# Expert weights in four row blocks of 32 partitions, and the matmuls that spread them issued in pairs

## The chip, the cores and the metric

The kernel runs on one core of one Trainium2 chip. The metric is the device time of one launch in microseconds (us), the median of three runs. A core has TensorE (PE, with its weight loads shown apart as PEld), VectorE (DVE), ScalarE (ACT), GpSimd (POOL) and the queue engine SyncE (SP).

## The reference, cut to what matters

The program is a two-layer block over 2 x 512 tokens of width 128: cross attention, a mixture of eight experts with expert-chosen tokens, a second cross attention, and a second mixture of experts. The change touches the last stage alone. There, 1024 tokens are routed to 4 of 32 experts of width 64; a shared expert of width 128 is added:

```
logits  = tokens @ router_weight.T;  scores = sigmoid(logits)
# keep the 2 best of 4 groups of 8 experts, of those the 4 best experts
topk_w  = 2.5 * scores[topk] / (sum(scores[topk]) + 1e-20)
out    += sum over experts e:  topk_w[e] * down_w[e] @ (silu(gate_w[e] @ t) * (up_w[e] @ t))
out    += shared_down @ (silu(shared_gate @ t) * (shared_up @ t))
```

Every expert is computed for every token, and the weight of an expert that was not chosen is zero.

## The kernel before, in words

**Tiling of the last stage.** Tokens lie in two halves (b = 0, 1) of 512 columns. Two experts make one chunk of 128 hidden rows, so there are 16 chunks and, as number 16 (`CH`), the shared expert: 17 chunks (`CHS`) for each half and 34 in all, numbered n = 0 to 33. For each chunk TensorE issues:

- `gate_up(n)`: three matmuls for gate and three for up (high and low parts, L1058 to L1060), 128 rows by 512 columns each, into PSUM banks n % 2 and 2 + n % 2. The three for up wait for the product `mul_up(n-2)`.
- `spread(n)`: one matmul (L1084) that copies each token's weight of the two experts to the 64 hidden rows of each, into bank 4 + m % 2 (m numbers the chunks without the shared one). It waits for `hw_ready` to reach m - 1, that is for `mul_w` number m - 2, which read the same bank.
- `down_mm(n)`: three matmuls (L1095, L1096, L1098), summed in bank 6; the third waits for the low part.

The other engines: ScalarE takes silu of gate (L719) and rounds the weighted hidden value to its high part (`hidden_hi`, L710). VectorE multiplies by up (`mul_up`, L1483) and by the spread weights (`mul_w`, L1496). GpSimd makes the low part (L524), and from chunk 29 on VectorE does (`low_last`, L1501).

**Order.** Every engine runs a fixed program of steps n = 0 to 38. The list `weigh[n]` says which chunks are weighted in step n: chunk n - 6 from step 6 on, and two chunks in each even step from 24 on. TensorE's step is `gate_up(n)`, then `spread(m)` for the chunks in `weigh[n]`, then `down_mm` for those in `weigh[n-2]`. VectorE's step is `mul_w` for the chunks in `weigh[n]`, `mul_up(n)`, `low_last` for late chunks, and, at the ends of steps 8, 10, 12 and 14, one of the four parts of the routing of the second half (`route_groups`, `route_mask`, `route_top`, `route_weights`, L1424 to L1475).

**The weights.** `route_weights` splits each weight into three bf16 parts in `wp` (token partitions; part-major, 3 x 32 columns). `weights(b)` transposes `wp` in four matmuls (L1051), ScalarE copies the result to `wT`, 96 partitions by 1024 tokens. The stationary operand of the spread is `esel`, 96 x 2048, ones where the row's expert is the column's; GpSimd builds it from the identity in three copies (`spread_rows`, L458) during the softmax stage.

Of the kernel before, what the change touches and what calls it, by code (L numbers as in the profile page):

```python
# [5 lines left out]
ALU = mybir.AluOpType  # L6
ACT = mybir.ActivationFunctionType
X = mybir.AxisListType.X
F32 = mybir.dt.float32
BF16 = mybir.dt.bfloat16  # L10
# [3 lines left out]
P = 128  # L14
B = 2
T = 8
TB = T // B
N = T * P
# [16 lines left out]
E1, I1 = 32, 64  # L35
NG, GE = 4, 8
CH = E1 * I1 // P
CHS = CH + 1
# [11 lines left out]
def block_kernel(nc, x, ctx, ctx_t, cols, f_pair, f_head, row, w_kv, wq_t, w_out, w1, w2, b2, l1w, gate, up, down,  # L50
                 out):
    es = ExitStack()
    with es:
        def sb(name, shape, dt=F32):
            return es.enter_context(nc.sbuf_tensor(name, shape, dt))

        def sem(name):
            return es.enter_context(nc.semaphore(name))
# [3 lines left out]
        def bank(b, a=0, n=512, p=P):  # L62
            return ps[0:p, b, a:a + n]

        def bank16(b):
            return ps[:, b, :].bitcast(BF16)
# [11 lines left out]
        ident = sb("ident", [P, P])  # L78
        ident16 = sb("ident16", [P, P], BF16)
# [4 lines left out]
        pair_sel = sb("pair_sel", [2, P])  # L84
        digit_i = sb("digit_i", [P, NM], I32)
        digits = sb("digits", [P, SEARCH, NM], I32)
        esel = sb("esel", [3 * E1, CH * P], BF16)
        earlier = sb("earlier", [P, NG, NG])
        scan_keep = sb("scan_keep", [P, TB, E1])

# [81 lines left out]
        r1 = sb("r1", [P, TB, E1])  # L172
        r2 = sb("r2", [P, TB, E1])
        r3 = sb("r3", [P, TB, E1])
        n4 = sb("n4", [P, 2, TB])
        wp = sb("wp", [P, TB, 3, E1], BF16)
        wT = sb("wT", [3 * E1, N], BF16)
        W = TB * P


# [41 lines left out]
        weigh, chunk = [], 0  # L222
# [4 lines left out]
            chunk += many  # L227
        weigh += [[], []]

        BACK = next(step for step in range(len(weigh)) if CH in weigh[step]) + 2  # L230

        def hidden(n):

# [13 lines left out]
        consts_ready = sem("consts_ready")  # L247
# [35 lines left out]
        nrm_done = sem("nrm_done")  # L283
# [38 lines left out]
        zqhi_ready = sem("zqhi_ready")  # L322
        zqlo_ready = sem("zqlo_ready")
        ident16_ready = sem("ident16_ready")
        esel_ready = sem("esel_ready")
        dnhi_ready = sem("dnhi_ready")
        dnlo_ready = sem("dnlo_ready")
# [15 lines left out]
        wp_ready = sem("wp_ready")  # L343
# [50 lines left out]
        def _(pool):  # L394
# [7 lines left out]
            g = nc.gpsimd  # L402
# [11 lines left out]
            g.memset(ones16[:], 1.0).then_inc(consts_ready, 1)  # L414
            g.memset(vmain, 0.0).then_inc(vzero, 1)

            pool.wait_ge(ctx_stats, 1)
            link(g.tensor_scalar(rstdc[:], mvc[:, :, 1], EPS, None, ALU.add))
            g.tensor_tensor(rstdc[:], rstdc[:], neghalf[0:J, 0:B], ALU.pow).then_inc(ctx_rstd, 1)
# [31 lines left out]
                r = slice(512 * b, 512 * b + 512)  # L451
                g.tensor_tensor(zq_lo[:, r], zT[:, r], zq_hi[:, r].bitcast(F32), ALU.subtract).then_inc(zqlo_ready, 1)

            def spread_rows(part):

                r = slice(part * E1, (part + 1) * E1)
                pool.wait_ge(nrm_done, part + 3)
                g.tensor_copy(esel[r, :].rearrange("p (e k) -> p e k", e=E1),  # L458
                              ident[r, r].unsqueeze(2).broadcast_to([E1, E1, I1])).then_inc(esel_ready, 1)
                pool.wait_ge(esel_ready, part + 1)  # L460

            def down_low(half):

# [7 lines left out]
            for i in range(T):  # L471
                s = i % 2
                pool.wait_ge(rc_ready, i + 1)
                pool.wait_ge(exp_done, 2 * i + 2)
                if i >= 2:
                    pool.wait_ge(t_done, 3 * (i - 1))
                for j0, nj, at in ((0, JM, 0), (JM, JR, H * JM)):
                    ins = g.tensor_tensor(pn[:, s, at:at + H * nj].rearrange("p (h j) -> p h j", h=H),  # L478
                                          pe_[:, s, :, j0:j0 + nj],
                                          rc1[:, s].unsqueeze(2).broadcast_to([P, H, nj]), ALU.mult)  # L480
                ins.then_inc(nrm_done, 1)
                if i == 1:
                    low_parts(1)
                if 2 <= i < 5:
                    spread_rows(i - 2)
                if 5 <= i < 7:
                    down_low(i - 5)
                if i == T - 2:
                    ln(0, TB, 2).then_inc(ln_rstd, 1)
# [14 lines left out]
            for j, (whole, hi, lo) in enumerate(((gs, gate_hi, gate_lo), (us, up_hi, up_lo))):  # L504
                pool.wait_ge(split_hi, j + 1)
                for q in range(CUT):
                    r = slice(CHS * P // CUT * q, CHS * P // CUT * (q + 1))
                    ins = g.tensor_tensor(lo[:, r], whole[:, r], hi[:, r].bitcast(F32), ALU.subtract)
# [6 lines left out]
            for b in range(B):  # L515
                pool.wait_ge(zhi_ready, b + 1)
                r = slice(512 * b, 512 * b + 512)
# [11 lines left out]
        def _(act):  # L529
            a = nc.scalar  # L530
# [7 lines left out]
            for k in range(3):  # L538
                act.wait_ge(m_done, 2 * k + 1)
                nh = min(3, 8 - 3 * k)  # L540
                for b in range(B):
                    src = bank(3 + k, 0, nh * BJ).rearrange("p (h b j) -> p h b j", h=nh, b=B)
                    ins = a.activation(M[:, b, 6 * k:6 * k + 2 * nh:2, :], src[:, :, b, :], ACT.Copy)
# [20 lines left out]
            for k in range(4):  # L564
                act.wait_ge(vrem_ready, k + 1)
                for h2 in range(2):
                    r = slice(DH * h2, DH * h2 + DH)
# [128 lines left out]

            def weights_copy(b):
                act.wait_ge(wt_done, b + 1)
                a.activation(wT[:, 512 * b:512 * b + 512], bank16(7)[0:3 * E1, 512:1024], ACT.Copy)\
                 .then_inc(wT_ready, 1)  # L700

            def hidden_hi(n):
# [22 lines left out]
        def _(pe):  # L725
# [316 lines left out]
                    ins = mm(bank(7 - 2 * b, E1 * t, E1), zT[:, P * q:P * q + P], rwT, start=True, stop=True)  # L1042
                ins.then_inc(rl_done, 1)
            pe.wait_ge(gate_split, 2)
            pe.wait_ge(esel_ready, 3)

            def weights(b):
                pe.wait_ge(sig_ready, 2)
                pe.wait_ge(wp_ready, b + 1)
                for t in range(TB):  # L1050
                    ins = tr(bank16(7)[0:3 * E1, 512 + P * t:512 + P * t + P],  # L1051
                             wp[:, t].rearrange("p a e -> p (a e)"), ident16[:])
                ins.then_inc(wt_done, 1)

            def by_parts(to, hi, lo, c, b):

                w, r = slice(P * c, P * c + P), slice(512 * b, 512 * b + 512)
                mm(to, hi[:, w], z_hi[:, r], start=True, stop=False)  # L1058
                mm(to, hi[:, w], z_lo[:, r], start=False, stop=False)  # L1059
                return mm(to, lo[:, w], z_hi[:, r], start=False, stop=True)  # L1060
# [14 lines left out]
            def spread(n):  # L1075

                b, c = divmod(n, CHS)
                if c == CH:
                    return
                m = CH * b + c  # L1080
                if m >= 2:
                    pe.wait_ge(hw_ready, m - 1)
                pe.wait_ge(wT_ready, b + 1)
                mm(bank(4 + m % 2), esel[:, P * c:P * c + P], wT[:, 512 * b:512 * b + 512], start=True, stop=True)\  # L1084
                    .then_inc(wb_done, 1)

            def down_mm(n):
                b, c = divmod(n, CHS)
                if n == 0:
                    pe.wait_ge(dnlo_ready, 2)  # L1090
                if c == 0 and b == 1:
                    pe.wait_ge(yT_ready, 1)
                w, k = slice(P * c, P * c + P), n % 3
                pe.wait_ge(hwhi_ready, n + 1)
                mm(bank(6), dn_lo[:, w], hw_hi[:, k, :], start=(c == 0), stop=False)  # L1095
                mm(bank(6), dn_hi[:, w], hw_hi[:, k, :], start=False, stop=False)  # L1096
                wait_lo(pe, n)
                mm(bank(6), dn_hi[:, w], hw_lo[:, k, :], start=False, stop=(c == CH)).then_inc(dn_done, 1)  # L1098
# [9 lines left out]
            for n in range(len(weigh)):  # L1108
                if n == SECOND:
                    weights(1)  # L1110
                if n < B * CHS:
                    gate_up(n)
                if n == LEAD - 1:
                    weights(0)
                for m in weigh[n]:
                    spread(m)
                for m in weigh[n - 2] if n > 1 else []:
                    down_mm(m)
                if n == BACK + 1:
                    turn_back(0)  # L1120
# [5 lines left out]
        def _(dve):  # L1126
# [3 lines left out]
            def link(ins):  # L1130
                steps[0] += 1
                ins.then_inc(dve_step, 1)
                dve.wait_ge(dve_step, steps[0])
# [9 lines left out]
            def norm(t0, t1, r):  # L1143
                for t in range(t0, t1):
                    v.tensor_scalar(z[:, t, :], xs[:, t, :], mv[:, t, 0:1], r[:, t:t + 1], ALU.subtract, ALU.mult)\
                     .then_inc(z_ready, 1)

            dve.wait_ge(ld["ctx"], 16)
            for b in range(B):
                ins = v.bn_stats(stc[:, b, :], c_nat[:, b, :])  # L1150
# [310 lines left out]
            def route_weights(b):  # L1461

                link(v.tensor_tensor(r3[:], r3[:], sc[:, b], ALU.mult))
                link(v.tensor_reduce(n4[:, 0, :], r3[:], X, ALU.add))
                link(v.tensor_scalar(n4[:, 0, :], n4[:, 0, :], 1e-20, None, ALU.add))
                link(v.reciprocal(n4[:, 1, :], n4[:, 0, :]))
                link(v.scalar_tensor_tensor(out=r3[:], in0=r3[:], scalar=2.5,
                                            in1=n4[:, 1, :].unsqueeze(2).broadcast_to([P, TB, E1]),
                                            op0=ALU.mult, op1=ALU.mult))
                if b == 1:  # L1470
                    dve.wait_ge(wt_done, 1)
                link(v.tensor_copy(wp[:, :, 0, :], r3[:]))
                link(v.tensor_tensor(r1[:], r3[:], wp[:, :, 0, :], ALU.subtract))
                link(v.tensor_copy(wp[:, :, 1, :], r1[:]))
                v.tensor_tensor(wp[:, :, 2, :], r1[:], wp[:, :, 1, :], ALU.subtract).then_inc(wp_ready, 1)  # L1475

            def mul_up(n):

# [109 lines left out]
```

## Time and profile before

| what | value |
|---|---|
| median of three runs | 268.47 us (268.38 to 270.29) |
| the profiled execution's own time | 268.98 us |
| its span in the trace | 267.3 us |
| PE busy | 241.0 us (90%) |
| DVE busy | 189.0 us (71%) |
| ACT busy | 114.6 us (43%) |
| POOL busy | 108.9 us (41%) |
| spread matmuls (L1084) | 32, 391 ns each in the median |
| last stage, first `gate_up` to the end of the span | about 177 to 267.3 us |

A matmul's record lasts longer than the time by which it moves the next one on: they are pipelined. The granted clock of TensorE is at full speed (2.4 GHz) in all of the 40 slices of the span.

### The profile page before, as it was taken

To read this page: it belongs to the slowest core of one execution; us is meant where nothing else is said; L and a number is where in the kernel's file an instruction comes from. 1 tells how busy PE (TensorE), PEld (TensorE's weight loads), DVE (VectorE), ACT (ScalarE), POOL (GpSimd) and SP (SyncE) were. 2 spreads that over 40 slices of the span, in tenths; PEclk is the share of its full clock that TensorE was granted. 3 is DMA by queue.
4 is the path that set the end of the run, shared out by engine and by line. 5 is a ranking of instruction groups with operands and counts; after the bars stand their busy time and mean duration, and the time that the engine had idled before them with its cause. 6 is when DMAs were issued, how large, how long until landed. Compare 5 with 4: busy or idle time off the path is not lost. (4 is left out here: it accounts for less than half of the span.)

```text
span 267.3 us, 4557 instructions
## 1 busy us (share of the span) xinstructions
PE 241.0 (90%) x1648; PEld 175.7 (66%) x1648; DVE 189.0 (71%) x570; ACT 114.6 (43%) x210; POOL 108.9 (41%) x117
## 2 busy tenths in 40 slices
PE   4899999999998666999899999797999889999984
PEld 1684777777786223466799856474676567777763
DVE  1798677778876788890445585869699985475674
ACT  2048554474442810054833303272544445545550
POOL 6351739867761000209700030330155345575620
PEclk9999999999999999999999999999999999999999
DMA  6608052000006900000000000000000000001001
GB/s 206 214 16 280 0 223 113 0 0 4 1 2 235 391 5 0 0 2 2 1 2 0 2 0 2 1 0 0 2 0 1 1 0 2 0 0 39 2 0 39
DMA packets 5342, 11.98 MB, mean 45 GB/s; under 512 B 559, under 2 KB 4169, under 8 KB 4681
## 3 DMA queue, kind: packets, MB, share of 16 engines
q1 hardware_dynamic: 5029, 10.65, 11.5%
q10 hardware_dynamic: 292, 1.05, 1.1%
q8 instruction: 13, 0.21, 0.3%
q14 instruction: 8, 0.07, 0.1%
HBM read 11.16 MB, written 0.52 MB: 44 GB/s over the span
## 5 line engine op out<-in xcount | busy, mean ns | idle before, releaser
L524 POOL TENSOR_TENSOR hw_lo<-region,hw_hi 128x512 fp32r<-128x512 f32 x29 | 37.2, 1295 | 40.4 <-ACT hw_hi L710 40.4
L719 ACT ACTIVATE region<-ps 128x512 f32<-128x512 f32 x34 | 20.3, 599 | 35.2 <-PE ps L1060 28.7
L1496 DVE TENSOR_TENSOR region<-region,ps 128x512 f32<-128x512 f32 x32 | 21.5, 686 | 17.7 <-PE ps L1084 9.8
L732 PE MATMUL ps<-ones 128*128 128x512 bf16 x113 | 29.0, 394 | 3.1 <-POOL ones L414 3.1
L478 POOL TENSOR_TENSOR region<-region,rc 128x1024 f32<-128x1024 f32 (+1 forms) x16 | 19.4, 1235 | 12.2 <-DVE rc L1247 12.1
L1483 DVE TENSOR_TENSOR region<-region,ps 128x512 f32<-128x512 f32 x34 | 23.0, 681 | 1.4 <-PE ps L1060 1.3
L710 ACT ACTIVATE hw_hi<-region 128x512 fp32r<-128x512 f32 x34 | 20.7, 624 | 6.7 <-DVE region L1496 5.5
L862 PE MATMUL ps<-U,region 128*128 128x128 f32 (+1 forms) x160 | 19.9, 279 | 0.2 <-ACT region L597 0.2
L862 PEld LDWEIGHTS ps<-U,region 128*128 128x128 f32 (+1 forms) x160 | 18.5, 191 | 1.3 <-issue 0.4
L732 PEld LDWEIGHTS ps<-ones 128*128 128x128 bf16 x113 | 10.3, 100 | 12.5 <-POOL ones L414 3.1
L1095 PE MATMUL ps<-hw_hi,dn_lo 128*128 128x512 f32 x34 | 18.2, 537 | 0.0
L425 POOL TENSOR_SCALAR veps<-mv 128x4 f32<-128x4 f32 (+2 forms) x7 | 1.6, 233 | 40.5 <-DVE mv L1140 36.0
L597 ACT ACTIVATE region<-ps 128x512 f32<-128x512 f32 x16 | 8.7, 595 | 21.5 <-PE ps L848 21.5
L1058 PE MATMUL ps<-z_hi,up_hi 128*128 128x512 f32 x34 | 13.9, 409 | 4.4 <-DVE region L1483 4.4
L1235 DVE TENSOR_REDUCE mx<-ps 128x12 f32<-128x924 f32 (+1 forms) x16 | 12.6, 787 | 5.3 <-PE ps L832 5.3
L649 ACT ACTIVATE region<-ps 128x1024 bf16<-128x1024 bf16 x8 | 8.3, 1034 | 18.8 <-PE ps L934 18.8
L1098 PE MATMUL ps<-hw_lo,dn_hi 128*128 128x512 f32 x34 | 13.6, 399 | 0.9 <-DVE hw_lo L1501 0.9
L663 ACT ACTIVATE wk<-ps,cl 128x128 f32<-128x128 f32 x32 | 9.3, 384 | 11.3 <-PE ps L961 11.3
L1058 PE MATMUL ps<-z_hi,gate_hi 128*128 128x512 f32 x34 | 14.1, 413 | 0.0
L1096 PE MATMUL ps<-hw_hi,dn_hi 128*128 128x512 f32 x34 | 13.4, 394 | 0.0
L1060 PE MATMUL ps<-z_hi,gate_lo 128*128 128x512 f32 x34 | 13.3, 391 | 0.0
L1060 PE MATMUL ps<-z_hi,up_lo 128*128 128x512 f32 x34 | 13.3, 391 | 0.0
(254 smaller groups left out, 580.3 us busy)
## 6 DMA issues: line engine op xcount, KB each, us to landing
w1s<-in_w_dram SPq DMA_DIRECT2D x1, 2048.0 KB, 8.3
w2s<-in_w_dram SPq DMA_DIRECT2D x1, 2048.0 KB, 12.8
dn<-in_down_dram SPq DMA_DIRECT2D x1, 1088.0 KB, 7.4
gs<-in_gate_dram SPq DMA_DIRECT2D x1, 1088.0 KB, 5.1
us<-in_up_dram SPq DMA_DIRECT2D x1, 1088.0 KB, 7.4
wk<-in_w_kv_dram ACTq DMA_DIRECT2D x1, 512.0 KB, 4.7
wqT<-in_wq_t_dram SPq DMA_DIRECT2D x1, 512.0 KB, 7.0
xs<-in_x_dram ACTq DMA_DIRECT2D x1, 512.0 KB, 6.6
```

The costliest lines, as they stand in the source:

```text
L478: ins = g.tensor_tensor(pn[:, s, at:at + H * nj].rearrange("p (h j) -> p h j", h=H), pe_[:, s, :, j0:j0 + nj], rc1[:, s].unsqueeze(2).broa ...
L524: g.tensor_tensor(hw_lo[:, n % 3, :], hidden(n), hw_hi[:, n % 3, :].bitcast(F32), ALU.subtract)\
L710: a.activation(hw_hi[:, n % 3, :], hidden(n), ACT.Copy).then_inc(hwhi_ready, 1)
L719: a.activation(sg[:, n % 2, :], bank(n % 2), ACT.Silu).then_inc(sg_ready, 1)
L732: mm(bank(b), ones16[:], ones16[:].unsqueeze(1).broadcast_to([P, 4, P]), start=True, stop=True)
L862: ins = mm(bank(6 + s, 0, P), pT[0:r, s, c, :], U[0:r, b, c, :], start=(c == 0), stop=(c == NC - 1))
L1058: mm(to, hi[:, w], z_hi[:, r], start=True, stop=False)
L1060: return mm(to, lo[:, w], z_hi[:, r], start=False, stop=True)
L1095: mm(bank(6), dn_lo[:, w], hw_hi[:, k, :], start=(c == 0), stop=False)
L1098: mm(bank(6), dn_hi[:, w], hw_lo[:, k, :], start=False, stop=(c == CH)).then_inc(dn_done, 1)
L1483: v.tensor_tensor(hu[:, n % NHU, :], sg[:, n % 2, :], bank(2 + n % 2), ALU.mult).then_inc(hu_ready, 1)
L1496: v.tensor_tensor(hw[:, m % NHW, :], hu[:, n % NHU, :], bank(4 + m % 2), ALU.mult).then_inc(hw_ready, 1)
```

## The change

Nothing is computed otherwise. `wp` and `wT` are laid out in four blocks of 32 partitions, one for each group of 8 experts; a block holds its 8 experts' three bf16 parts in 24 partitions and 8 zeros, which GpSimd writes once at the start. `esel` becomes 128 x 512: a row has ones where the row's number modulo 8 is the column's expert, built in one copy from a small tensor `mod8` that VectorE reduces from the identity. Chunk c takes its two experts from block c % 4 (`held(c)` gives the place of its weights). A spread matmul now contracts 24 rows of one block instead of 96. The list `spreads` replaces `weigh` in TensorE's step: the spreads of chunks c and c + 1, c even, are issued one right behind the other in the step in which the first was issued before: steps 6, 8, 10, 12, 14, 16, 18, 20 for the first half and 23, 24, 26, 27, 28, 30, 31, 32 for the second. The waits in `spread` have the same form.

```
-        esel = sb("esel", [3 * E1, CH * P], BF16)
+        mod8 = sb("mod8", [P, GE])
+        esel = sb("esel", [P, GE * I1], BF16)
-        wp = sb("wp", [P, TB, 3, E1], BF16)
-        wT = sb("wT", [3 * E1, N], BF16)
+        wp = sb("wp", [P, TB, NG, 4, GE], BF16)
+        wT = sb("wT", [P, N], BF16)
...
+        spreads, told = [[] for _ in weigh], set()
+        for step, ms in enumerate(weigh):
+            for n in ms:
+                pair = [n, n + 1] if n % CHS + 1 < CH and (n + 1) // CHS == n // CHS else [n]
+                for j in pair:
+                    if j % CHS != CH and j not in told and (n % CHS) % 2 == 0:
+                        told.add(j)
+                        spreads[step].append(j)
+        def held(c):
+            return c if c == CH else c % NG * (CH // NG) + c // NG
...
+            g.memset(wp[:, :, :, 3, :], 0.0).then_inc(wpad_ready, 1)
...
-            def spread_rows(part):
-                r = slice(part * E1, (part + 1) * E1)
-                pool.wait_ge(nrm_done, part + 3)
-                g.tensor_copy(esel[r, :].rearrange("p (e k) -> p e k", e=E1),
-                              ident[r, r].unsqueeze(2).broadcast_to([E1, E1, I1])).then_inc(esel_ready, 1)
-                pool.wait_ge(esel_ready, part + 1)
+            def spread_rows():
+                pool.wait_ge(mod8_ready, 1)
+                g.tensor_copy(esel[:].rearrange("p (e k) -> p e k", e=GE),
+                              mod8[:].unsqueeze(2).broadcast_to([P, GE, I1])).then_inc(esel_ready, 1)
...
-                if 2 <= i < 5:
-                    spread_rows(i - 2)
+                if i == 2:
+                    spread_rows()
...
-                a.activation(wT[:, 512 * b:512 * b + 512], bank16(7)[0:3 * E1, 512:1024], ACT.Copy)\
+                a.activation(wT[:, 512 * b:512 * b + 512], bank16(7)[:, 512:1024], ACT.Copy)\
...
-                    ins = tr(bank16(7)[0:3 * E1, 512 + P * t:512 + P * t + P],
-                             wp[:, t].rearrange("p a e -> p (a e)"), ident16[:])
+                    ins = tr(bank16(7)[:, 512 + P * t:512 + P * t + P],
+                             wp[:, t].rearrange("p g a e -> p (g a e)"), ident16[:])
...
-                mm(bank(4 + m % 2), esel[:, P * c:P * c + P], wT[:, 512 * b:512 * b + 512], start=True, stop=True)\
+                r, at = slice(32 * (c % NG), 32 * (c % NG) + 3 * GE), P * (c // NG)
+                mm(bank(4 + m % 2), esel[r, at:at + P], wT[r, 512 * b:512 * b + 512], start=True, stop=True)\
                     .then_inc(wb_done, 1)
...
-                for m in weigh[n]:
+                for m in spreads[n]:
                     spread(m)
...
+            dve.wait_ge(consts_ready, 1)
+            v.tensor_reduce(mod8[:], ident[:].rearrange("p (k e) -> p e k", e=GE), X, ALU.add).then_inc(mod8_ready, 1)
...
-                link(v.tensor_copy(wp[:, :, 0, :], r3[:]))
-                link(v.tensor_tensor(r1[:], r3[:], wp[:, :, 0, :], ALU.subtract))
-                link(v.tensor_copy(wp[:, :, 1, :], r1[:]))
-                v.tensor_tensor(wp[:, :, 2, :], r1[:], wp[:, :, 1, :], ALU.subtract).then_inc(wp_ready, 1)
+                split = lambda a: a[:].rearrange("p t (g e) -> p t g e", g=NG)
+                link(v.tensor_copy(wp[:, :, :, 0, :], split(r3)))
+                link(v.tensor_tensor(split(r1), split(r3), wp[:, :, :, 0, :], ALU.subtract))
+                link(v.tensor_copy(wp[:, :, :, 1, :], split(r1)))
+                v.tensor_tensor(wp[:, :, :, 2, :], split(r1), wp[:, :, :, 1, :], ALU.subtract).then_inc(wp_ready, 1)
```

## Rows read from the trace of the kernel before

**Rows 1.** The page, busy time, share of the span, instructions of each engine.

```profile
PE 241.0 (90%) x1648; PEld 175.7 (66%) x1648; DVE 189.0 (71%) x570; ACT 114.6 (43%) x210; POOL 108.9 (41%) x117
```

**Rows 2.** Busy time by stretch: length, PE, PEld, DVE, ACT, POOL, clock, DMA.

```profile
197.90:216.10 18.20, 16.27 (x69) 11.13 (x68) 17.52 (x42) 7.89 (x14) 7.71 (x6) 1.00 0.00 1
216.10:259.30 43.20, 43.20 (x193) 32.11 (x193) 26.67 (x43) 22.29 (x42) 25.61 (x20) 1.00 0.03 7
```

**Rows 3.** Waits, 176 to 268 us: us in total, times, longest.

```profile
DVE region L1496 <- PE ps L1084: 9.8, 10, 1.6
...
PE ps L1058 <- DVE region L1483: 4.4, 6, 1.6
```

**Rows 4.** Chain of waits, 252 to 256 us: start, length, work.

```profile
252.70 0.23 PE ps L1084
252.94 0.24 PE ps L1095
...
255.00 0.45 PE ps L1084 x2
```

**Rows 5.** Timeline of PE, 60.6 to 62.1 us: start, length, instruction.

```profile
60.69 0.38 PE L830 MATMUL ps<-M_lo,zq_hi 128*128 128x462 f32 x1
60.90 0.37 PE L831 MATMUL ps<-M_hi,zq_lo 128*128 128x462 f32 x1
61.21 0.37 PE L832 MATMUL ps<-crow,ones 3*128 3x462 bf16 x1
61.51 0.47 PE L829 MATMUL ps<-M_hi,zq_hi 128*128 128x462 f32 x1
61.82 0.38 PE L830 MATMUL ps<-M_lo,zq_hi 128*128 128x462 f32 x1
```

**Rows 6.** The 3-row matmuls of line 832: shortest, median, longest in ns.

```profile
L832 PE MATMUL ps<-crow,ones x24: 303/368/371, 21.5 to 70.7; 3*128 3x462 bf16 x16, 3*128 3x308 bf16 x8
```

**Rows 7.** Timeline of PE, 13.5 to 20 us: matmuls of 64 and 128 rows.

```profile
13.98 2.74 PE L771 MATMUL ps<-kT,wqT 64*128 64x154 f32 x32
...
16.64 1.31 PE L785 MATMUL ps<-xnT,wv 128*128 128x154 f32 x8
```

**Rows 8.** Timeline, 201.7 to 217.5 us: steps 12 to 17 of PE, VectorE beside them.

```profile
202.50 0.39 PE L1084 MATMUL ps<-wT,esel 96*128 96x512 bf16 x1
...
203.10 0.69 DVE L1496 TENSOR_TENSOR region<-region,ps 128x512 f32<-128x512 f32 x1
...
206.00 1.22 DVE L1451 TENSOR_TENSOR r<-sf,top 128x128 f32<-128x128 f32 x1
...
207.15 0.28 DVE L1452 TENSOR_TENSOR r<-sf,top 128x128 f32<-128x128 f32 x1
...
213.59 0.39 PE L1084 MATMUL ps<-wT,esel 96*128 96x512 bf16 x1
...
214.76 0.68 DVE L1496 TENSOR_TENSOR region<-region,ps 128x512 f32<-128x512 f32 x1
...
216.09 0.50 PE L1058 MATMUL ps<-z_hi,up_hi 128*128 128x512 f32 x1 [0.72 <-DVE region L1483]
```

**Rows 9.** Timeline, 257 to 263.2 us: the tail.

```profile
257.13 0.68 DVE L1501 TENSOR_TENSOR hw_lo<-region,hw_hi 128x512 fp32r<-128x512 f32 x1
...
258.52 0.69 DVE L1496 TENSOR_TENSOR region<-region,ps 128x512 f32<-128x512 f32 x1 [0.71 <-PE ps L1084]
259.13 0.68 DVE L1483 TENSOR_TENSOR region<-region,ps 128x512 f32<-128x512 f32 x1
...
260.46 0.50 PE L1098 MATMUL ps<-hw_lo,dn_hi 128*128 128x512 f32 x1 [0.88 <-DVE hw_lo L1501]
```

**Rows 10.** Timeline of POOL: a wait at the start, a copy to esel, the product after it.

```profile
6.14 0.23 POOL L418 TENSOR_SCALAR rstdc<-mvc 77x2 f32<-77x2 f32 x1 [1.34 <-DVE mvc L1153]
...
46.34 1.88 POOL L458 CAST esel<-ident 32x2048 bf16<-32x2048 f32 x1
49.08 2.43 POOL L478 TENSOR_TENSOR region<-region,rc 128x1024 f32<-128x1024 f32 x2 [0.86 <-DVE rc L1247]
```

More of the change, by code:

```diff
@@ L228, in block_kernel @@
         weigh += [[], []]
+        spreads, told = [[] for _ in weigh], set()
[6 more added lines that the diff above has]
+                        spreads[step].append(j)
+        assert sorted(told) == [n for n in range(B * CHS) if n % CHS != CH]
         BACK = next(step for step in range(len(weigh)) if CH in weigh[step]) + 2
+        def held(c):
+            return c if c == CH else c % NG * (CH // NG) + c // NG
         def hidden(n):
@@ L324, in block_kernel @@
         ident16_ready = sem("ident16_ready")
+        mod8_ready = sem("mod8_ready")
+        wpad_ready = sem("wpad_ready")
         esel_ready = sem("esel_ready")
@@ L1044, in _ @@
             pe.wait_ge(gate_split, 2)
-            pe.wait_ge(esel_ready, 3)
+            pe.wait_ge(esel_ready, 1)
             def weights(b):
@@ L1049, in weights @@
                 pe.wait_ge(wp_ready, b + 1)
+                pe.wait_ge(wpad_ready, 1)
                 for t in range(TB):
-                    ins = tr(bank16(7)[0:3 * E1, 512 + P * t:512 + P * t + P],
-                             wp[:, t].rearrange("p a e -> p (a e)"), ident16[:])
+                    ins = tr(bank16(7)[:, 512 + P * t:512 + P * t + P],
+                             wp[:, t].rearrange("p g a e -> p (g a e)"), ident16[:])
                 ins.then_inc(wt_done, 1)
             def by_parts(to, hi, lo, c, b):
-                w, r = slice(P * c, P * c + P), slice(512 * b, 512 * b + 512)
+                w, r = slice(P * held(c), P * held(c) + P), slice(512 * b, 512 * b + 512)
                 mm(to, hi[:, w], z_hi[:, r], start=True, stop=False)
@@ L1092, in down_mm @@
                     pe.wait_ge(yT_ready, 1)
-                w, k = slice(P * c, P * c + P), n % 3
+                w, k = slice(P * held(c), P * held(c) + P), n % 3
                 pe.wait_ge(hwhi_ready, n + 1)
```

## The prediction

> **What bounds the kernel now.** I read the page's busy times first, and see that TensorE is busy nine tenths of the span [rows 1]. That is an average, so I cut the last stage into stretches [rows 2]. From 216.1 to 259.3 us PE is busy for all of 43.2 us, and what TensorE no longer does there is saved. From 197.9 to 216.1 us VectorE is busy for 17.52 of 18.20 us: it carries the routing of the second half between its products and sets the pace, and PE's work saved there is only waited for. The waits say the same: PE's up matmuls waited 4.4 us in six places for mul_up; VectorE waited 9.8 us for spreads, which costs nothing where PE is the bound [rows 3]. The clock is full in both stretches and plays no part.
>
> **What a spread costs now.** The chain of waits is one PE matmul after another, 0.23 us each. An isolated spread adds its 0.23 us and makes the next 0.24: I take 0.24 us. Two in a row add 0.45 us [rows 4]. The last stage has 22 isolated ones and 5 doubles, the doubles in steps 24, 26, 28, 30 and 32.
>
> **What a pair costs after.** The second spread of a pair uses other rows of the array. That such matmuls overlap, the trace shows: 32 matmuls of 64 rows, from two halves of the array, took 2.74 us, while 8 of 128 rows and the same 154 columns took 1.31 us [rows 7]. That is 0.086 us for one of 64 rows and 0.164 us for one of 128. But no 24-row matmul stands there, and the nearest rows speak of a price. The 3-row matmul of line 832 ends 0.31 us after the full-row one before it (61.27 to 61.58), and the next full-row one ends 0.40 us after that (to 61.98), while full-row ones end 0.20 us (before) and 0.22 us (after) behind one another [rows 5]; I take 0.21. So going into a narrow matmul costs 0.10 us and coming out 0.19, 0.29 us together; line 832 has 24 of them, all with the same length of record [rows 6]. The 96-row spread shows no such thing [rows 4]. I take the 3-row rows for the 24-row spreads, since both fit in one block of 32 rows. A pair then costs 0.23 + 0.10 for the first, 0.02 for the second in its shadow, 0.19 on the way out: 0.54 us. Bounds: 0.25 us if nothing is paid at the edges, 0.75 us if it is paid and the second does not overlap.
>
> The Trainium skill (TensorEngine Tiling (Array Packing), Key Properties) has the rule behind it: changing the tiling mode, not just the tile, drains the engine. It gives no price; with the measured one it turns a saving of 0.23 us a pair into a loss of 0.06, and without it the first bound would hold.
>
> **Pairs where PE is the bound.** After step 17 ten pairs stand where there were 20 spreads, 10 isolated and 5 doubles: 10 x 0.54 = 5.40 against 10 x 0.24 + 5 x 0.45 = 4.65 us. That is +0.75 us (bounds -2.15 and +2.85).
>
> **A wait moved forward.** The second spread of a pair needs mul_w two chunks back, as before, but is asked for one step earlier. In steps 10, 12, 14 and 16 that mul_w stands on VectorE behind a part of the routing. Step 12: PE comes to its spreads at 202.50 us, and mul_w(5), which spread(7) needs, runs from 203.10 to 203.79 us. Step 16: PE comes at 213.59, mul_w(9) runs from 214.76 to 215.44 us [rows 8]. Behind the waiting spread are queued the three down matmuls and the next three gate matmuls, which wait for nothing and fill the gap today. PE stands idle today as well, but later, at the up matmuls (the last of these waits ends at 216.09 us), and the routing's end sets both, so the loss is not summed over the four places: the last one counts. After: spread(11) starts at 215.50, then 0.23 for itself, 0.19 on the way out, 0.69 for down, 0.69 for gate; the up matmuls of step 17 start at 217.30 where they started at 216.09. Their restart costs 0.11 today (a record of 0.50 instead of 0.39), which the short weight load of the spread mostly avoids: +1.10 us. Spread(11) itself is then done, -0.24. Sum +0.86 us. Unknown is where VectorE's routing ends. It is slowed when a POOL product runs beside it: line 1451 took 1.22 us, its twin 1452 took 0.28 [rows 8]. POOL's products move with the down matmuls, so one hit more or less is open: plus or minus 0.9.
>
> In steps 24, 28 and 32 the second spread needs the mul_w that opens VectorE's same step. By the spacing of 0.61 us between VectorE's products (258.52 to 259.13) [rows 9] it ends about when PE arrives: I put +0.1 us in all. Pairs of steps 6 to 14 fall where VectorE is the bound: nothing, their cover being the waits of the stretch to 216.1 us.
>
> **The tail.** Spread(32) moves from step 33 to 32. Today mul_w(32) starts at 258.52 us after VectorE waited 0.71 us for it; mul_up(33) and the low part of chunk 30 follow, and PE waits 0.88 us for that, until 260.46 [rows 9]. After, mul_w(32) follows the low part begun at 257.13 directly: 257.73, mul_up(33) 258.33, the low part 258.93 to 259.61, PE goes on at 259.66. That is 0.80 us sooner, of which the spread's 0.24 is counted above: -0.56 us.
>
> **The rest costs nothing.** Two of three esel copies (1.88 us each) go and the third is shorter; POOL waits for VectorE behind the first of them for 0.86 us anyway [rows 10], so no engine gains. The memset of padding runs in the 1.34 us that POOL waits at the start; mod8 is one short VectorE reduce while it waits for its first load. Without these covers each would cost a few tenths of a us. Transposes, the wT copy and the splits of wp keep their count and length.
>
> **Sum.** +0.75 + 0.86 + 0.10 - 0.56 = +1.15 us. The profiled execution took 268.98 us, of which 267.3 is span, so it would take 270.1. It lies 0.5 us above the median; against the median of 268.47 I forecast 269.6 us.
>
> **Rivals.**
>
> 1. *Nothing is paid at the edges, and the pair overlaps.* For it: the 64-row matmuls come through twice as fast [rows 7]. Against: 24 matmuls of 3 rows [rows 5, 6]. Pairs: -2.15; the moved wait 0.86 - 0.19 = +0.67; PE arrives earlier in steps 24, 28 and 32 and waits there some 0.25 us each, +0.7; tail -0.56. Sum -1.3: 267.1 us. The Trainium skill (TensorE: Matmul & The Clock Gate, Measured speedup vs the span model) is on this side: it lets packed matmuls start 4 ns apart and knows no edges. Chance 0.20.
> 2. *The pair is serial and pays the edges* (the other side). The second spread has a wait of its own; if its weights are not loaded during the first, each pair costs 0.75 us: +2.85 + 0.86 + 0.1 - 0.56 = +3.2, 271.7 us. It decides once a pair costs over 0.69 us; then the whole passes 1%. Against it: the 64-row matmuls overlap across waits too. Chance 0.10.
> 3. *VectorE's routing ends later*, by one more hit of a POOL product: +0.9 on the forecast, 270.5 us. Chance 0.12. One hit fewer gives 268.7 us, chance 0.10.
> 4. *The forecast's mechanism*, 269.0 to 270.2 us: chance 0.48.
>
> The range reaches from rival 1 to short of rival 2: 266.9 to 271.1 us. A change of this kernel's time under 1% (2.7 us) can't be told from none. Faster than 265.8 us would need the pairs at 0.25 us and none of the new waits: 0.05. Slower than 271.15 us is rival 2 and the end of 3: 0.12. Within 1%: 0.83.
>
> **What would show it.** In the chain of waits a pair should take 0.77 us from the end of the last up matmul to the end of the first down matmul, with the two spreads starting about 0.02 us apart. A wait of PE for line 1496 should stand ahead of the second spread near 203, 209 and 215 us. The last third down matmul's wait for a low part should shrink from 0.88 to about 0.2 us. The forecast fails if the ends around a pair lie as close as around a 96-row spread, or if no wait shows at the second spreads.

## The result and the profile after

The changed kernel takes 271.38 us in the median (271.26 to 272.83, four runs), the kernel before 268.71 us beside it: a ratio of 1.0103, with a 95% interval of 1.007 to 1.0136. It is 2.7 us slower. The profiled execution took 271.30 us with a span of 269.6, against 268.98 and 267.3. The forecast was 269.6 us with a range to 271.1, so the time lies outside. The ratios here leave out slow executions and are no quotient of two medians, so the two can differ by some tenths of a per cent. The line of the page, for [rows 1]:

```profile
PE 242.9 (90%) x1648; PEld 175.4 (65%) x1648; DVE 190.5 (71%) x571; ACT 114.3 (42%) x210; POOL 104.0 (39%) x116
```

The shares are as before. PE is busy for 1.9 us and VectorE for 1.5 us more, which doesn't say where 2.3 us went. The same two stretches as in [rows 2], and the waits of [rows 3]; lines 1084, 1496, 1058, 1483, 1095 and 1098 of before are now 1102, 1517, 1075, 1504, 1113 and 1116 (each experiment has its own numbers, so its rows are read by the tiles):

```profile
198.10:218.30 20.20, 17.34 (x69) 11.86 (x69) 19.48 (x45) 7.81 (x14) 8.88 (x7) 1.00 0.00 1
218.30:261.20 42.90, 42.90 (x189) 30.71 (x188) 25.75 (x40) 21.06 (x39) 24.50 (x20) 1.00 0.02 7
```

```profile
DVE region L1517 <- PE ps L1102: 13.2, 10, 2.0
...
PEld ps L1102 <- DVE region L1517: 4.4, 5, 1.4
```

The first stretch, where VectorE sets the pace, grew from 18.2 to 20.2 us, and TensorE now waits with its spreads (line 1102; the row is that of their weight loads) for mul_w (line 1517).

**A pair.** PE's timeline around spreads 12 and 13, in which two instructions of one line stand in one row:

```profile
220.82 0.39 PE L1077 MATMUL ps<-z_hi,up_lo 128*128 128x512 f32 x1
221.14 0.39 PE L1102 MATMUL ps<-wT,esel 24*128 24x512 bf16 x2
221.46 0.50 PE L1113 MATMUL ps<-hw_hi,dn_lo 128*128 128x512 f32 x1
221.80 0.40 PE L1114 MATMUL ps<-hw_hi,dn_hi 128*128 128x512 f32 x1
```

Two spreads take hardly longer together (0.39 us) than one does alone. But the first ends 0.32 us after the up matmul (221.21 to 221.53) and the down matmul 0.43 us behind the pair (221.96), where neighbours end 0.23 us apart. These are the edges of [rows 5], here with 24 rows.

**Step 16 and 17**, for [rows 8]:

```profile
213.58 1.29 POOL L540 TENSOR_TENSOR hw_lo<-region,hw_hi 128x512 fp32r<-128x512 f32 x1 [1.21 <-ACT hw_hi L726]
213.61 1.34 DVE L1493 CAST wp<-r 128x128 bf16<-128x128 f32 x1
...
215.02 0.38 PE L1102 MATMUL ps<-wT,esel 24*128 24x512 bf16 x1
...
215.78 0.68 DVE L1517 TENSOR_TENSOR region<-region,ps 128x512 f32<-128x512 f32 x1
...
216.52 0.39 PE L1102 MATMUL ps<-wT,esel 24*128 24x512 bf16 x1 [1.12 <-DVE region L1517]
216.83 0.50 PE L1113 MATMUL ps<-hw_hi,dn_lo 128*128 128x512 f32 x1
...
218.32 0.39 PE L1075 MATMUL ps<-z_hi,up_hi 128*128 128x512 f32 x1
```

The second spread waits 1.12 us for mul_w(9), and everything queued behind it with it. And the cast of `wp` in VectorE's routing lasts 1.34 us, to 0.08 us past the end of the GpSimd product beside it; the next cast, alone, takes 0.23.

Each of the four routing parts holds one operation that is lengthened by over 0.6 us in this way, in the kernel before as well (in three parts the first operation is lengthened too, by up to 0.2 us). The rows before (the third is line 1451 in [rows 8]) and the first three after:

```profile
196.71 0.93 DVE L1429 TENSOR_TENSOR sum<-best 128x16 f32<-128x16 f32 x1
...
200.91 1.37 DVE L1439 TENSOR_TENSOR gg<-gg 128x64 f32<-128x64 f32 x1
...
212.31 0.82 DVE L1465 TENSOR_SCALAR n<-n 128x4 f32<-128x4 f32 x1
```

```profile
196.86 1.25 DVE L1449 TENSOR_TENSOR sum<-best 128x16 f32<-128x16 f32 x1
...
202.11 1.42 DVE L1462 TENSOR_TENSOR sf<-sf,gm 128x128 f32<-128x128 f32 x1
...
207.64 1.31 DVE L1477 TENSOR_TENSOR r<-r,n 128x128 f32<-128x128 f32 x1
```

Where no product runs beside them these operations take 0.17 to 0.29 us. So the long hits cost 0.74, 1.15, 0.93 and 0.65 us before, and 1.06, 1.13, 1.02 and 1.11 after: four in either kernel, but 0.85 us longer in all.

**The tail**, for [rows 9]:

```profile
260.50 0.69 DVE L1517 TENSOR_TENSOR region<-region,ps 128x512 f32<-128x512 f32 x1
...
261.44 0.69 DVE L1504 TENSOR_TENSOR region<-region,ps 128x512 f32<-128x512 f32 x1 [0.25 <-PE ps L1077]
...
262.78 0.50 PE L1116 MATMUL ps<-hw_lo,dn_hi 128*128 128x512 f32 x1 [0.20 <-DVE hw_lo L1522]
```

PE's wait for the low part of chunk 30 shrank from 0.88 to 0.20 us.

**Where the time went.** I cut each trace at five events: the start of the first mul_w (a), the end of mul_w(9), the last behind the routing (b), the end of the first of the three up matmuls of step 17 (c) and of step 33 (d), and the end of the third down matmul of chunk 30 (e). The end is that of SyncE's last drain, 0.2 us before the end of the span. Each number is a difference of two such times, in us; "parts" is the sum of the four routing parts of steps 8 to 14, each from the start of its mul_up, less the 0.60 us that a product takes, to the next mul_w.

| kernel | to a | a to b | b to c | c to d | d to e | e to end | a to end | parts |
|---|---|---|---|---|---|---|---|---|
| before | 190.56 | 24.88 | 1.15 | 41.15 | 3.22 | 6.08 | 76.48 | 12.56 |
| after | 190.78 | 25.68 | 2.25 | 42.16 | 2.40 | 6.08 | 78.57 | 13.33 |
| narrow_single | 190.46 | 25.64 | 1.15 | 44.39 | 3.31 | 6.04 | 80.53 | 12.74 |
| order_only | 189.94 | 25.19 | 2.06 | 41.15 | 2.41 | 6.06 | 76.87 | 12.91 |
| pairs_late_only | 193.83 | 24.74 | 1.16 | 42.74 | 2.41 | 6.08 | 77.13 | 12.39 |
| tail_only | 191.96 | 24.89 | 1.15 | 41.52 | 2.41 | 6.07 | 76.04 | 12.57 |
| same_block | 190.71 | 24.84 | 2.26 | 43.83 | 2.40 | 6.04 | 79.37 | 11.02 |
| rows_64 | 193.73 | 25.68 | 2.26 | 42.08 | 2.40 | 6.06 | 78.48 | 13.31 |
| short_pool_old | 190.10 | 21.80 | 1.35 | 41.09 | 3.22 | 6.04 | 73.50 | 9.46 |
| short_pool_new | 191.10 | 22.64 | 2.27 | 42.23 | 2.41 | 6.06 | 75.61 | 9.69 |
| cut4_old | 191.79 | 23.32 | 1.15 | 41.59 | 3.22 | 6.08 | 75.36 | 10.74 |
| cut4_tail | 192.25 | 23.32 | 1.15 | 41.96 | 2.41 | 6.08 | 74.92 | 10.74 |
| cut4_new | 189.81 | 23.38 | 2.26 | 42.17 | 2.41 | 6.07 | 76.29 | 10.80 |

The first column moves by up to 4 us from execution to execution, whatever the kernel. Where it is high, TensorE's granted clock fell for a while before the last stage; that scatter is also in the medians, so differences under 1 us are read from "a to end". These are from one profiled execution each, but kernels with the same orders agree closely (a to b 25.68 in the changed kernel and rows_64, 24.88 and 24.89 before and in tail_only). The row of the page of pairs_late_only:

```profile
PEclk9999999999997799999999997999999999999999
```

### The profile page after: what moved, and what is told of

Same layout as the page of the kernel before. It is cut to its first block, busy times and chain, and to the rows that moved or that the text cites. A ratio compares the mean times of both kernels' runs of the same rounds, so it can differ in the third digit from the quotient of the medians.

```text
span 269.6 us, 4554 instructions
## 1 busy us (share of the span) xinstructions
PE 242.9 (90%) x1648; PEld 175.4 (65%) x1648; DVE 190.5 (71%) x571; ACT 114.3 (42%) x210; POOL 104.0 (39%) x116
## 4 chain that ended last, share of the span: by engine, by line
PE 65%; DVE 26%; issue 3%; POOL 2%; DMA 2%; ACT 1%; DVEq 0%
PE ps L878 5%; PE ps L1075 4%; PE ps L957 4%; PE ps L996 4%; PE ps L1076 4%; PE ps L1077 4%; PE ps L748 3%; PE ps L1113 3%; DVE z L1163 3%; PE ps L1116 3%; PE ps L987 2%; PE ps L848 2%; DVE cmp L1345 2%; PE ps L1114 2%; PE ps L977 2%
## 5 line engine op out<-in xcount | busy, mean ns | idle before, releaser
L1113 PE MATMUL ps<-hw_hi,dn_lo 128*128 128x512 f32 x34 | 15.1, 443 | 0.0
L1116 PE MATMUL ps<-hw_lo,dn_hi 128*128 128x512 f32 x34 | 13.5, 396 | 0.2 <-DVE hw_lo L1522 0.2
L1266 DVE TENSOR_REDUCE sm<-region 128x16 f32<-128x1232 f32 x8 | 11.4, 1431 | 2.7 <-ACT region L604 2.3
L1076 PE MATMUL ps<-z_lo,gate_hi 128*128 128x512 f32 x34 | 13.3, 392 | 0.0
```

## The experiments

My theory after the result had four terms: narrow matmuls pay for their edges; the wait moved forward holds TensorE up at the end of the routing; the routing itself ends later, because one more long GpSimd product falls beside an operation of it; the tail gains. Rivals: all of the loss is in the narrow matmuls, or all in the order; or the new layout of `wp` makes the routing slower. (The rows above put the third term right: there is no long hit more, the four are longer.)

### narrow_single: the new layout in the old order

```
-                for m in spreads[n]:
+                for m in weigh[n]:
                     spread(m)
```

> The changed kernel with the spreads issued in the old steps, one by one as before (22 alone, 5 doubles), all of 24 rows. Theory (a narrow matmul pays its edges, 0.10 us going in and 0.21 coming out): from step 17 on, 21 spreads in 11 places alone and 5 doubles, so 16 places x 0.31 us = +5.0, less the overlap in the doubles (5 x 0.21 = 1.0), so about +4.0 against the kernel before; the second half of the routing ends as before give or take one hit of a POOL product; no tail gain. About 272.7 us, slower than the changed kernel by 1.3 us. Rival (the edges come only with a pair, or the loss is all in the order of the spreads): as the kernel before, 268.7 us.

273.82 us (ratio 1.016, 1.0105 to 1.0215). From a to the end it takes 4.05 us more than before. The size is as forecast, its make-up is not: 3.24 us lie in c to d and 0.76 in a to b. Between c and d stand 10 of the 11 isolated spreads and the 5 doubles; the eleventh, of step 33, falls into PE's wait of the tail (d to e +0.09). Of the 0.76 us, 0.58 have come before the first part of the routing starts (mul_up of step 8 starts 4.42 us behind a, 3.84 before): there VectorE waits for the spreads, and their edges count. The four parts show only 0.18. An isolated one:

```profile
219.92 0.39 PE L1077 MATMUL ps<-z_hi,up_lo 128*128 128x512 f32 x1
220.24 0.38 PE L1102 MATMUL ps<-wT,esel 24*128 24x512 bf16 x1
220.55 0.50 PE L1113 MATMUL ps<-hw_hi,dn_lo 128*128 128x512 f32 x1
```

The ends lie at 220.31, 220.62 and 221.05 us. It costs 0.31 + 0.43 - 0.23 = 0.51 us against 0.24 for one of 96 rows, as much as a whole pair. The rival falls: the edges come with the narrow matmul and not with the pair.

### order_only: the old layout in the new order

```
+        # the list `spreads` of the change
...
-                for m in weigh[n]:
+                for m in spreads[n]:
                     spread(m)
```

> The kernel before (96-row spreads, its layout) with the changed kernel's order of the spreads. Theory: the moved wait costs as in the changed kernel (+0.9 us and the later end of the routing, up to +0.8), each pair 0.45 us instead of 0.53 (the ten last pairs against the old spreads: -0.15), the tail -0.6. About +0.9 us, 269.6 us. Rival (the order costs nothing, the loss is all in the narrow matmuls): pairs -0.15 and tail -0.6, 268.0 us.

269.12 us (ratio 1.0024, 0.9989 to 1.006); by the cuts 0.39 us more than before. The moved wait is there (b to c 2.06 instead of 1.15, +0.91) and so is the tail (-0.81). The end of the routing moved by 0.31, not 0.8. So the order costs something that the tail nearly gives back, and the rest of the changed kernel's loss needs the narrow matmuls. PE and VectorE at step 16:

```profile
213.53 0.39 PE L1094 MATMUL ps<-wT,esel 96*128 96x512 bf16 x1
...
214.45 0.68 DVE L1506 TENSOR_TENSOR region<-region,ps 128x512 f32<-128x512 f32 x1
...
215.19 0.39 PE L1094 MATMUL ps<-wT,esel 96*128 96x512 bf16 x1 [1.26 <-DVE region L1506]
215.23 0.58 PE L1105 MATMUL ps<-hw_hi,dn_lo 128*128 128x512 f32 x1
```

The spread waits as in the changed kernel, but the down matmul behind it ends at 215.81, 0.23 us after it.

### pairs_late_only: no pairs while VectorE does the routing

```
             for n in ms:
+                if 4 <= n <= 11:
+                    told.add(n)
+                    spreads[step].append(n)
+                    continue
```

> The changed kernel with its pairs, except that the eight spreads of steps 10 to 17 go one by one in the old steps (24 rows each). Theory: no wait for line 1517 ahead of a second spread in the routing; PE's edges (0.31 us each) fall into time in which PE waits for VectorE, except for the last (step 17, +0.3 us). The moved wait (+0.9) and the extra hits of POOL products (+0.8) go: pairs +0.8, step 17 +0.3, tail -0.6, start +0.2, so +0.7: 269.4 us, 2 us faster than the changed kernel. Rival (the routing ends later whatever the order is, because wp has another layout): only 0.9 us faster, 270.5 us.

269.85 us (ratio 1.0055, 1.0013 to 1.0096), 0.65 us more than before by the cuts, where +0.7 was forecast with 0.2 of it before a. (c to d grew by 1.59 and not by 1.1: the single narrow spread of step 17, put at 0.3, costs 0.51 there.) Both b-terms went: a to b is 24.74 and b to c 1.16. The rival that the layout of `wp` makes the routing late falls, for the layout is the new one here and the four parts take 12.39 us against 12.56 before. What stays is the price of narrow matmuls, in c to d.

### tail_only: the old kernel with its last spreads moved

```
+        spreads = [list(ms) for ms in weigh]
+        spreads[31], spreads[32], spreads[33] = [29, 30], [31, 32], []
...
-                for m in weigh[n]:
+                for m in spreads[n]:
```

> The kernel before with only the spreads of the last steps moved: chunk 30 from step 32 to 31, 31 stays, 32 from step 33 to 32. Theory: mul_w(32) follows the low part without its wait of 0.71 us, PE's wait for the low part of chunk 30 shrinks from 0.88 to about 0.2 us: -0.7 us, 268.0 us, a little faster than both kernels. Rival (the tail's gain in the changed kernel came from PE being late, not from the spread): 268.7 us.

269.26 us, ratio 0.9983 (0.9948 to 1.0018): not told apart from before by the runs, where 268.0 was forecast. By the cuts it is 0.44 us faster; d to e falls by 0.81 as in the changed kernel, c to d grows by 0.37, since spread(32) now lies in it (0.22) and ends 0.16 us late for its wait for mul_w(30). So the tail's gain comes from the earlier spread, and not from PE being late.

### same_block and rows_64: which rows overlap, and which pay

```
-                r, at = slice(32 * (c % NG), 32 * (c % NG) + 3 * GE), P * (c // NG)
+                g = c % NG - c % 2
+                r, at = slice(32 * g, 32 * g + 3 * GE), P * (c // NG)          # same_block
...
+                r, at = slice(64 * (c % 2), 64 * (c % 2) + 64), P * (c // NG)  # rows_64
```

Both leave out the right weights: the spreads read those of other experts, or sums over two blocks, and the output is not the reference's.

> The changed kernel with both spreads of a pair reading the same block of 32 rows (the second chunk of a pair gets the weights of other experts). Theory (the 3 ns between the ends of two spreads come from two different blocks): the second spread ends 0.21 us after the first, as two 96-row ones do; the eight undisturbed pairs after step 17 cost 0.21 us more each, the two that wait for line 1517 nothing more: +1.7 us on the changed kernel. Rival (any two narrow matmuls overlap): no change.

272.04 us in its one run. PE's timeline at the same pair:

```profile
219.92 0.39 PE L1077 MATMUL ps<-z_hi,up_lo 128*128 128x512 f32 x1
220.24 0.60 PE L1103 MATMUL ps<-wT,esel 24*128 24x512 bf16 x2
220.77 0.50 PE L1114 MATMUL ps<-hw_hi,dn_lo 128*128 128x512 f32 x1
```

The two take 0.60 us together instead of 0.39, and c to d is 1.67 us longer than in the changed kernel, as forecast (+1.7). The overlap is real and needs two blocks; the edges stay (220.31 to 220.62; 220.84 to 221.27).

> The changed kernel with spreads of 64 rows, the first of a pair from the lower half of the partitions and the second from the upper (the weights are then sums over two blocks, so other numbers). Theory (any matmul narrower than the full array pays its edges, whatever its rows): ends 0.32 us after the up matmul, 0.00 for the second, 0.43 for the down matmul behind, as with 24 rows; time as the changed kernel. Rival (only matmuls within one block of 32 rows pay): 0.23, 0.00 and 0.23 us, the late pairs 0.29 us cheaper each.

274.13 us in its one run, with the clock low before a; by the cuts 78.48 us against 78.57.

```profile
223.77 0.39 PE L1077 MATMUL ps<-z_hi,up_lo 128*128 128x512 f32 x1
224.09 0.39 PE L1102 MATMUL ps<-wT,esel 64*128 64x512 bf16 x2
224.41 0.50 PE L1113 MATMUL ps<-hw_hi,dn_lo 128*128 128x512 f32 x1
```

The ends are those of the 24-row pair within 0.01 us. 64 rows pay the same edges; 96 rows pay none [rows 4].

### short_pool_old and short_pool_new: GpSimd's products nearly taken away

```
+                few = slice(0, 8 if 3 <= n <= 9 else W)
-                g.tensor_tensor(hw_lo[:, n % 3, :], hidden(n), hw_hi[:, n % 3, :].bitcast(F32), ALU.subtract)\
+                g.tensor_tensor(hw_lo[:, n % 3, few], hidden(n)[:, few], hw_hi[:, n % 3, few].bitcast(F32),
...
```

> The changed kernel with GpSimd's low parts of chunks 3 to 9 cut to 8 of 512 columns (the rest of the low part is stale, so the output differs). Theory (VectorE's routing is lengthened by each long GpSimd product that runs beside one of its operations): in the routing parts of steps 10, 12 and 14 no operation over 0.5 us is left, each part is 1.0 to 1.4 us shorter, and its end no longer differs from the kernel before with the same cut by more than 0.3 us (it differs by 0.8 with the full products). Rival (the new layout of wp or the moved spreads lengthen the routing themselves): the difference of 0.8 us at the end of the routing stays.

> The kernel before with the same cut of GpSimd's low parts of chunks 3 to 9. Theory: routing parts of steps 10, 12 and 14 shorter by 1.1, 0.9 and 0.8 us; PE becomes the bound there, so the time falls by 1.5 to 2 us, to about 267. The changed kernel with the cut stays 1.0 to 1.5 us above this one (edges, waits of late pairs, less the tail), where without the cut it is 2.1 us above. Rival: still 2.1 us above.

The old kernel with the cut takes 265.82 us (ratio 0.9876, 0.9843 to 0.9909), the new one 268.56 us (0.9983, 0.9955 to 1.0011). The old one thus gained more than the 1.5 to 2 us forecast, 2.98 by the cuts. VectorE and GpSimd in the new one, where [rows 8] have a 1.22 us and the changed kernel a 1.34 us operation:

```profile
212.00 0.23 DVE L1494 CAST wp<-r 128x128 bf16<-128x128 f32 x1
212.17 0.20 POOL L541 TENSOR_TENSOR hw_lo<-region,hw_hi 128x8 fp32r<-128x8 f32 x1 [2.32 <-ACT hw_hi L727]
212.26 0.29 DVE L1495 TENSOR_TENSOR r<-r,wp 128x128 f32<-128x128 f32 x1
```

The routing parts of steps 10, 12 and 14 take 1.69, 2.66 and 2.43 us in both kernels, to 0.01 us; with full products they took 3.02, 3.59 and 3.27 before and 3.01, 3.67 and 3.75 after. So the new layout adds nothing to the routing, and what differed were the hits. The other half of the forecast failed: b is still 0.84 us later in the new kernel, and "a to end" differs by 2.11 us, as without the cut, so the rival had the number. The parts show 0.23 of it, in step 8, whose product is uncut in both. The rest stands in the trace of the new kernel, at mul_w(6):

```profile
204.36 0.69 DVE L1518 TENSOR_TENSOR region<-region,ps 128x512 f32<-128x512 f32 x1 [0.51 <-DVE region L1505]
```

It starts 1.80 us behind mul_w(5), where it follows after 1.21 us in the old one, because its spread starts only at 203.88 us: 0.03 (ahead of the routing) + 0.23 + 0.58 = 0.84 us. With the routing shorter TensorE is the bound there too: the second spread of step 10 starts 0.68 us behind the first, having waited for line 1518, and PE is busy without a gap from there to that spread. So this pair of runs shows that the parts become alike without the hits, but its b holds a wait for TensorE and can't tell what the hits cost at full length; cut4_new can.

### cut4_old, cut4_tail, cut4_new: GpSimd's products in four pieces

```
-                g.tensor_tensor(hw_lo[:, n % 3, :], hidden(n), hw_hi[:, n % 3, :].bitcast(F32), ALU.subtract)\
...
+                cuts = 4 if 2 <= n <= 9 else 1
+                for q in range(cuts):
+                    few = slice(W // cuts * q, W // cuts * (q + 1))
+                    ins = g.tensor_tensor(hw_lo[:, n % 3, few], hidden(n)[:, few], hw_hi[:, n % 3, few].bitcast(F32),
+                                          ALU.subtract)
+                ins.then_inc(hwlo_ready, 1)
```

> The kernel before with GpSimd's low parts of chunks 2 to 9 issued as four products of 128 columns each, nothing left out. Theory (a VectorE operation waits behind the one GpSimd instruction that runs, not behind its whole work): no routing operation waits longer than about 0.4 us for one hit, the routing parts of steps 8 to 14 are together 1.5 to 3 us shorter (with the products cut to 8 columns: 3.1), and the time falls by 1.5 to 2.5 us, to about 266.5. Rival (VectorE is held up by the sum of GpSimd's work, since the next piece goes first): routing as before, 268.5 us or, with the start-up of 24 more instructions, a little more.

269.12 us, ratio 0.9986 (0.9949 to 1.0023): not told apart from before, where about 266.5 us was forecast; by the cuts 1.12 us faster. GpSimd and VectorE at the same cast:

```profile
212.43 1.35 POOL L527 TENSOR_TENSOR hw_lo<-region,hw_hi 128x128 fp32r<-128x128 f32 x3
...
213.07 0.37 DVE L1476 CAST wp<-r 128x128 bf16<-128x128 f32 x1
213.47 0.45 DVE L1477 TENSOR_TENSOR r<-r,wp 128x128 f32<-128x128 f32 x1
213.96 0.23 DVE L1478 CAST wp<-r 128x128 bf16<-128x128 f32 x1
```

A VectorE operation does get in between two pieces. A piece takes 0.45 us, so the four take longer than the 1.29 of a whole, and several operations are hit a little. The parts together fall by 1.82 us, within the 1.5 to 3 forecast. But c to d is 0.44 us longer, and the trace says why: the third down matmul of step 17 needs the low part of chunk 9, which now comes later.

```profile
217.63 0.50 PE L1102 MATMUL ps<-hw_lo,dn_hi 128*128 128x512 f32 x1 [0.20 <-POOL hw_lo L527]
```

It ends 0.69 us behind the one before it, at 218.13, and 0.27 before.

> The same with the order of the last spreads of the kernel with the changed tail (chunk 30 in step 31, 31 and 32 in step 32). Theory: the gains stand in different stretches and add up: 0.5 us below the one with the four products alone, about 266.0, below both kernels. Rival: the tail's gain is lost, equal times.

This is cut4_old with the edit of tail_only. 267.58 us, ratio 0.9963 (0.9932 to 0.9993): 0.4% faster than before, by 1.56 us by the cuts, though not the 266.0 us forecast. The changed kernel took 271.38 us, not run beside it. The gains add up: 0.44 us over cut4_old, where 0.5 was forecast. PE's wait at the tail:

```profile
260.58 0.50 PE L1105 MATMUL ps<-hw_lo,dn_hi 128*128 128x512 f32 x1 [0.19 <-DVE hw_lo L1508]
```

> The changed kernel with the same four products. Theory: its routing gains at least as much as the old one's (it has the longer hits: 13.3 against 12.6 us for the four parts), but stays 2.0 to 2.2 us above the old kernel with four products, as with the products cut short (2.1), since TensorE becomes the bound there and pays the edges and the waits: about 268.7 us. Rival (the hits were the whole of what is unexplained, so only 1.3 us above): 267.8 us.

269.27 us, ratio 0.9998 (0.997 to 1.0026). By the cuts it is 2.28 us faster than the changed kernel and 0.93 us slower than cut4_old. I had forecast 2.0 to 2.2, and the rival's 1.3 was nearer. Here the routing parts take 10.80 and 10.74 us and b comes at 23.38 and 23.32, alike: with the hits made small and VectorE still the bound, the 0.8 us at b are gone. What is left is 0.06 (b) + 1.11 (moved wait) + 0.58 (c to d) - 0.81 (tail). The 0.58 is not a cheaper price of the pairs: cut4_new's c to d is that of the changed kernel (42.17 and 42.16), and cut4_old's holds the 0.44 us of its wait in step 17. Without that the difference would be about 1.4 us, the rival's 1.3.

## Why the prediction was wrong

The sign was right, slower, but the profiled executions differ by 2.3 us where 1.15 was forecast, and the time is out of the range. The signs named for the mechanism all came: 0.75 us from the end of the last up matmul to that of the first down (0.77 forecast), waits for mul_w ahead of the second spreads at 204.31, 210.38 and 216.52 us, and 0.20 us of wait at the tail. Of the steps:

- **The price of a pair was right.** 0.54 us forecast from 3-row matmuls, 0.32 + 0.00 + 0.43 - 0.23 = 0.52 us measured. So was the rule of the Trainium skill (TensorEngine Tiling (Array Packing), Key Properties) that a change of tiling mode drains the engine: the same edges stand at 24 and 64 rows and none at 96. The Trainium skill's 4 ns between packed matmuls (TensorE: Matmul & The Clock Gate, Measured speedup vs the span model) agree as well, 0.005 us or less between the ends of the two spreads, but rival 1, which took them without the edges, falls.
- **Rival 2, a serial pair, falls** too: 271.7 us lay close to the time for another reason. In same_block its pair was built, and that kernel is 0.8 us slower from a to the end than the changed one though it drew short routing parts (11.02 us).
- **The waits of late pairs were undersized.** Forecast +0.10 us. Spreads 26 and 32 (steps 28 and 32) waited 0.19 and 0.17 us. Pairs and waits together (c to d): +0.85 forecast, +1.01 measured. Ten pairs at 0.52 us make +0.55 and the two waits 0.36; the last 0.1 us is not traced to any place.
- **The moved wait was right**: +1.10 us forecast and 2.25 - 1.15 = +1.10 measured, given the routing's end. **The tail was right**: -0.80 and -0.82.
- **The step that failed is the end of VectorE's routing.** I took its shift as zero, with plus or minus 0.9 left to rival 3 at a chance of 0.12 (and 0.10 for the other sign). It came 0.80 us later, of which the four parts show 0.77: the four hits became 0.85 us longer together, 0.32 of it in step 8 and 0.46 in step 14, where one fell wholly on the cast of `wp`. Rival 3's size came, to within 0.1 us, but not its mechanism: there was not one long hit more. That one more would have cost about as much is luck. With the new layout but the old order in the routing (pairs_late_only) b is 0.14 us earlier than before, and with the hits made small (cut4_new against cut4_old) it is 0.06 us later, so the shift is neither the layout's nor that of a pair as such. Hits of GpSimd's products were in [rows 8]; what I left undone was to move those products by the new waits and lay them over the routing. Those of chunks 2 to 8 start 0.5 to 1.8 us later after the change.
- **The start was taken as equal** and a came 0.22 us later. VectorE's first operation on a loaded tensor started at 5.47 instead of 5.29 us. Other kernels with the same first lines had it at 4.83 to 5.30 us, so that is scatter.

Sum: +0.22 + 0.80 + 1.10 + 1.01 - 0.82 = +2.31 us, the difference of the spans. With +0.8 for the longer hits and +0.2 of scatter the forecast of 270.1 us against the profiled execution would have been 271.1; it took 271.30.

Rival 3 as a whole, 270.5 us, also fell short, by the late waits, the start, a median of before that was 0.24 us higher this time, and medians that lie 0.35 us further apart than the profiled executions (2.67 against 2.32). The range was too narrow at the top because it treated the routing's end and the serial pair as alternatives, each within the same few tenths, and allowed for neither together with anything else.

What stays open: the last 0.1 us between c and d, and how often each hit falls as it did, since each kernel's hits were read from one execution.

## What to carry to other kernels

Packing two small matmuls into different row blocks did not pay here: the overlap bought 0.21 us and the edges cost 0.28. Look in the trace for any narrow matmul between full ones, add up how late it and its successor end, and divide that over the group; by these numbers a group of three would gain, which is an estimate that no run tested. When an instruction is issued a step earlier on an in-order engine, ask what its wait stood behind on the other engine, and count what is queued after it. And where a rival engine's instruction lengthens operations on the critical engine, lay the shifted instruction over them before calling the effect unknown, or cut it into pieces, and then look for who waits for the last piece.

## What the runs showed of the hardware

- The edges do not depend on the rows used: matmuls of 3, 24 and 64 rows all end 0.08 to 0.10 us late, and the full matmul behind them 0.19 to 0.20 us late; one of 96 rows does not.
- A VectorE tensor_tensor, tensor_scalar or cast between SBUF tiles that starts beside a GpSimd product ended 0.03 to 0.15 us after it, however short it is itself (a cast of 0.23 us took 1.34). A max8 (0.17 to 0.19 us) and a tensor_reduce (0.29 us) beside one were not held up, and products that read PSUM kept their 0.68 us. The Trainium skill (SBUF — State Buffer, SBUF: two separate sides, the notes under its port diagram) has an exclusive lock on a pair of ports that GpSimd shares with VectorE's two-port modes and two-input operations between SBUF tiles, held for a whole instruction, and the trace agrees: the cast ends 0.08 us after the product. Beside pieces of 128 columns the longest of them took 0.56 us (a scan of 0.41 us).
- The hits turn on small shifts: same_block, whose first steps differ from the changed kernel's by 0.2 us a pair, had next to none in steps 8 and 10, whose parts took 1.85 and 1.79 us instead of 2.90 and 3.01. VectorE then waited for spreads, so its b gained almost nothing by it (24.84 us, 24.88 before).
